# Attention with one keys buffer set and one queries buffer set, and softmax sums folded once before TensorE

### Which function is being tuned?

```python
q = (xm @ Wq + bq).reshape(B, S, NH, DH)      # B=2, S=2048, NH=16, DH=32
k = (xm @ Wk + bk).reshape(B, S, NH, DH)
v = (xm @ Wv + bv).reshape(B, S, NH, DH)
q = q / DH
w = jnp.einsum('bqhc,bkhc->bhqk', q, k)
w = softmax(w, axis=-1)
y = jnp.einsum('bhqk,bkhc->bqhc', w, v).reshape(B, S, H)
x = x + g_msa[:, None, :] * (y @ Wo + bo)
...                                            # then layer norm, W1, gelu, W2
```

### What does the change do?

Keys get eight buffers and queries three, used by maxima and scores alike: the keys of the next group of heads are loaded during the three iterations before, and the queries two iterations ahead. The maxima run 20 ahead of the scores instead of 12 (the lead grows in iteration 0), so the row of maxima is due at an earlier score. The second level of folding is gone: TensorE multiplies both folded quads of eight tiles by ones, eight products in one bank. The fold of a quad is issued between the two adds that follow it instead of straight after its own adds. The sums are due one pair of tiles later.

```diff
-LEAD, BEFORE = 12, 3
+EARLY_LEAD, LEAD, BEFORE = 12, 20, 3
...
+def maxima_issued(i, s):
+
+    scores = N_SC * i + s
+    return EARLY_LEAD + scores + min(scores, N_SC) * (LEAD - EARLY_LEAD) // N_SC
...
+def row_at(i, s):
+
+    return i + 1 < N_IT and maxima_issued(i, s) <= N_MAX * (i + 1) + BEFORE - 1 < maxima_issued(i, s + 1)
...
-    return (b - 8) // 4 if b >= 8 and b % 4 == 0 else None
+    return ((b - 9) // 4,) if b >= 9 and b % 4 == 1 else ()
...
-        first_sum = sb("first_sum", [P, 4, HPG, TOK])
-        second_sum = [sb("second_sum", [P, HPG, TOK]), late.wo]
+        half_sum = [sb(f"half_sum{n}", [P, HPG, TOK]) for n in range(3)]
+        first_sum = [sb(f"first_sum{n}", [P, HPG, TOK]) for n in range(2)]
+        second_sum = [sb("second_sum0", [P, HPG, TOK]), late.wo]
...
                 if i + 2 < N_IT:
                     if i:
-                        sp.wait_ge(m_done, ring.count["max", i, N_MAX - 1])
-                    load_qm(i + 2)
-                if i + 1 < N_IT:
-                    if i:
                         sp.wait_ge(s_done, N_SC * i)
-                    load_qs(i + 1)
-                for c in range(BPB - 1 if qt == BPB - 1 else BPB):
-                    if qt == BPB - 2 and more_groups:
-                        sp.wait_ge(m_done, ring.count["max", i + 1, HPG * TT * (c + 1) - 1])
-                        load_km(group + 1, c)
-                    if qt == BPB - 1 and more_groups:
-                        sp.wait_ge(s_done, N_SC * i + HPG * CHUNK * (c + 1))
-                        load_ks(group + 1, c)
-                        sp.wait_ge(av_done, NKT * i + CHUNK * (c + 1))
-                        load_v(group + 1, c)
-                if i + 1 < N_IT:
-                    load_row(i + 1)
+                    load_q(i + 2)
+                if more_groups:
+                    for c in ((0,), (1,), (2, 3), ())[qt]:
+                        load_keys(group + 1, c)
                 if qt == BPB - 1 and more_groups:
-                    c = BPB - 1
-                    sp.wait_ge(s_done, N_SC * (i + 1))
-                    load_ks(group + 1, c)
-                    sp.wait_ge(av_done, NKT * (i + 1))
-                    load_v(group + 1, c)
+                    next_v(i, 0)
+                    next_v(i, 1)
+                load_row(i + 1)
+                if qt == BPB - 1 and more_groups:
+                    next_v(i, 2)
+                    next_v(i, 3)
...
-            def fold_half(h):
-                pool.wait_ge(*quad_done(2 * h))
-                pool.wait_ge(*quad_done(2 * h + 1))
-                accumulate(first_home(2 * h), first_home(2 * h + 1)).then_inc(half_folded, 16)
...
             for c in range(N_QUADS):
+                if c < LAST_QUAD:
+                    first_free(c)
+                    first_pair(c, PAIR[0])
+                if 1 <= c <= LAST_QUAD:
+                    fold_quad(c - 1)
+                if c < LAST_QUAD:
+                    first_pair(c, PAIR[1])
                 if c % QPI == QPI - 2 and c // QPI >= 2:
                     normalise(c // QPI - 2)
-                if c < LAST_QUAD:
-                    first_pair(c)
-                if c % 2 == 0 and 0 < c <= LAST_QUAD:
-                    fold_half(c // 2 - 1)
                 second_pair(c)
-                if c < LAST_QUAD:
-                    fold_quad(c)
...
                 if u < LAST_HALF:
-                    pe.wait_ge(half_folded, 16 * (u + 1))
+                    pe.wait_ge(*quad_done(2 * u))
                     for h in range(HPG):
-                        last = add_up(u, h, first_home(2 * u)[:, h, :], True, True)
+                        add_up(u, h, first_home(2 * u)[:, h, :], True, False)
+                    pe.wait_ge(*quad_done(2 * u + 1))
+                    for h in range(HPG):
+                        last = add_up(u, h, first_home(2 * u + 1)[:, h, :], False, True)
```

More of the change, by code:

```diff
@@ L104, in __init__, with key_spaces, query_spaces @@
         self.neg_max_row = sb("neg_max_row", [HPG * TT, P], F32R)
-def maxima_spaces(sh, late):
-    return [*sh.space[1:3], *late.space[0:2]], [sh.space[0], late.space[2]]
+def key_spaces(sh, late):
+    return [*sh.space[1:3], *late.space[0:2], late.space[4]]
+def query_spaces(sh, late):
+    return [sh.space[0], *late.space[2:4]]
 def load_stacked(sp, dst, src, parts, group, tok, done):
@@ L147, in project @@
         xb = [t.plain for t in late.space[3:5]]
-        km_space, qm_space = maxima_spaces(sh, late)
-        km, qm = [t.parts for t in km_space], [t.parts for t in qm_space]
-        qs0, ks0 = late.space[3].parts, late.space[4].parts
+        km, qm = [t.parts for t in key_spaces(sh, late)], [t.parts for t in query_spaces(sh, late)]
         stats = sb("stats", [P, TT, 6])
@@ L198, in project @@
         LAST_RESULT = 8
-        EARLY = [(0, n) for n in range(N_MAX)] + [(1, 0), (1, 1), "row"] + [(1, n) for n in range(2, LEAD)]
+        EARLY = [(0, n) for n in range(N_MAX)] + [(1, 0), (1, 1), "row"] + [(1, n) for n in range(2, EARLY_LEAD)]
         EARLY_ROW = EARLY.index("row")
@@ L286, in _ @@
             store(NBLK - 1, NBLK // 2 - 1, 1, False)
-            sp.wait_ge(next_in, 16 * 7)
-            sp.wait_ge(ones_early, 1)
+            sp.wait_ge(next_in, 16)
+            sp.wait_ge(ones_early, BPB)
             for s in qk_stored:
@@ L317, in _ @@
                 root(k)
-            pool.wait_ge(t_done, KT * NBLK)
-            pool.memset(ks0[STACK:STACK + 1, :, :].bitcast(F32), 1.0).then_inc(ones_early, 1)
+                if k >= BPB:
+                    c = k - BPB
+                    if c < 2:
+                        pool.wait_ge(w_split[c + 1], 1)
+                    else:
+                        pool.wait_ge(c_done, 6)
+                    pool.wait_ge(rstd_ready, k + 1)
+                    pool.memset(km[c][STACK:STACK + 1, :, :].bitcast(F32), 1.0).then_inc(ones_early, 1)
+                    pool.wait_ge(ones_early, c + 1)
         @block.vector
@@ L613, in _, with maxima_at, due_sums @@
                 body(k, k % 2, k < NBLK - 1)
-def due_sum(b):
+def maxima_issued(i, s):
+    scores = N_SC * i + s
+    return EARLY_LEAD + scores + min(scores, N_SC) * (LEAD - EARLY_LEAD) // N_SC
+def maxima_at(i, s):
+    return [(1 + g // N_MAX, g % N_MAX) for g in range(maxima_issued(i, s), maxima_issued(i, s + 1)) if 1 + g // N_MAX < N_IT]
+def row_at(i, s):
+    return i + 1 < N_IT and maxima_issued(i, s) <= N_MAX * (i + 1) + BEFORE - 1 < maxima_issued(i, s + 1)
+def due_sums(b):
     if b >= N_BLOCKS - 3:
-        return LAST_HALF + b - (N_BLOCKS - 3)
-    return (b - 8) // 4 if b >= 8 and b % 4 == 0 else None
+        first = LAST_HALF + b - (N_BLOCKS - 3)
+        return (first - 1, first) if first == LAST_HALF else (first,)
+    return ((b - 9) // 4,) if b >= 9 and b % 4 == 1 else ()
 class MaxRing:
@@ L634, in __init__ @@
         for i in range(N_IT):
[L635 to L639, removed]
+            for s in range(N_SC):
+                uses += [("max", j, n) for j, n in maxima_at(i, s)]
+                if row_at(i, s):
                     uses.append(("row", i + 1))
                 b, within = divmod(N_SC * i + s, 2 * HPG)
-                if within == 2 * HPG - 1 and due_sum(b) is not None and due_sum(b) <= LAST_HALF:
-                    uses.append(("sum", due_sum(b)))
+                if within == 2 * HPG - 1:
+                    uses += [("sum", u) for u in due_sums(b) if u <= LAST_HALF]
         self.bank, self.count, self.free_after = {}, {}, {}
@@ L671, in sem @@
             return ctx.enter_context(nc.semaphore(name))
[L673 to L676, removed]
+        w1_space, x_space = key_spaces(sh, late)[0:BPB], query_spaces(sh, late)[2]
+        keys = [t.parts for t in key_spaces(sh, late)] + [sb(f"keys{c}", [STACK + 1, HPG, TOK], F32R) for c in range(BPB + 1, 2 * BPB)]
+        queries = [t.parts for t in query_spaces(sh, late)]
         vs = sb("vs", [P, NKT, P])
         probs = sb("probs", [P, RING, HPG, TOK])
-        first_sum = sb("first_sum", [P, 4, HPG, TOK])
-        second_sum = [sb("second_sum", [P, HPG, TOK]), late.wo]
+        half_sum = [sb(f"half_sum{n}", [P, HPG, TOK]) for n in range(3)]
+        first_sum = [sb(f"first_sum{n}", [P, HPG, TOK]) for n in range(2)]
+        second_sum = [sb("second_sum0", [P, HPG, TOK]), late.wo]
         part_max, neg_max, neg_max_row = late.part_max, late.neg_max, late.neg_max_row
@@ L692, in attend @@
         ring = MaxRing()
-        km_in = [sem(f"km_in{c}") for c in range(BPB)]
-        ks_in = [sem(f"ks_in{c}") for c in range(BPB)]
+        key_in = [sem(f"key_in{u}") for u in range(2 * BPB)]
         v_in = [sem(f"v_in{c}") for c in range(BPB)]
-        qm_in = [sem(f"qm_in{u}") for u in range(2)]
-        qs_in = [sem(f"qs_in{u}") for u in range(2)]
+        q_in = [sem(f"q_in{u}") for u in range(3)]
         row_in = [sem(f"row_in{u}") for u in range(2)]
@@ L702, in attend @@
```

(125 more changed lines are left out.)

20 lines of the change are left out of this document (5 added, 15 removed).

### Where does the old version spend its time?

One profiled execution on the slowest core, in us unless ns is written; L12 is line 12 of the kernel. 1 busy time (PEld: TensorE's weight loads), 2 busy tenths in 40 slices (PEclk: granted clock), 3 DMA queues, 4 the chain that ended last, 5 costly groups with the idle time before them and its releaser, 6 DMA issues. The chain is left out here.

```text
span 2950.9 us, 38105 instructions
## 1 busy us (share of the span) xinstructions
PE 2772.5 (94%) x13737; PEld 1798.9 (61%) x13737; DVE 1992.3 (68%) x3320; ACT 1355.8 (46%) x2537; POOL 1862.3 (63%) x1073
## 2 busy tenths in 40 slices
PE   7999998898998999898998998999699999999998
PEld 5777754454554455454454555454388888888887
DVE  5557686776777677686786777674566657656654
ACT  2222365665666566566665666666312211221211
POOL 1000287787788787787887887887455555555553
PEclk9999999999999999899999999999899999999999
DMA  6564689979979979979989989977401001101000
GB/s 229 195 191 166 175 166 203 199 155 204 198 163 205 209 160 207 193 162 204 194 169 200 196 169 205 194 158 169 157 15 43 29 15 43 43 1 43 29 15 15
DMA packets 171355, 419.58 MB, mean 142 GB/s; under 512 B 26596, under 2 KB 43552, under 8 KB 147360
## 3 DMA queue, kind: packets, MB, share of 16 engines
q0 software_dynamic: 26784, 195.05, 33.3%
q1 hardware_dynamic: 123036, 204.81, 25.5%
q10 hardware_dynamic: 21348, 17.28, 2.3%
HBM read 162.30 MB, written 58.97 MB: 75 GB/s over the span
## 5 line engine op out<-in xcount | busy, mean ns | idle before, releaser
L954 DVE TENSOR_REDUCE part_max<-m_bank 128x1 f32<-128x512 f32 x1972 | 1211.7, 681 | 440.3 <-PE m_bank L1038 439.8
L932 ACT ACTIVATE probs<-s_bank 128x512 f32<-128x512 f32 x2048 | 1043.5, 622 | 519.1 <-PE s_bank L1055 415.4
L821 POOL TENSOR_TENSOR first_sum<-probs 128x1024 f32<-128x1024 f32 x248 | 617.1, 2636 | 26.6 <-PE m_bank L1071 26.4
L1065 PE MATMUL y_bank<-probs,vs 128*32 128x512 f32 x4096 | 520.7, 628 | 0.0
L1055 PE MATMUL s_bank<-late_parts,ks 97*128 97x512 f32 x768 | 321.6, 419 | 50.1 <-ACT probs L932 49.9
L1055 PE MATMUL s_bank<-qs,ks 97*128 97x512 f32 x768 | 321.9, 422 | 40.6 <-ACT probs L932 40.6
L1428 ACT ACTIVATE h<-up_bank,vecs 128x512 f32<-128x512 f32 x128 | 88.0, 687 | 575.4 <-PE up_bank L1456 575.4
L834 POOL TENSOR_TENSOR second_sum<-probs 128x1024 f32<-128x1024 f32 x128 | 320.7, 2668 | 3.8 <-PE m_bank L1071 3.8
L834 POOL TENSOR_TENSOR wo<-probs 128x1024 f32<-128x1024 f32 x124 | 310.0, 2641 | 0.0
L1065 PEld LDWEIGHTS y_bank<-probs,vs 128*32 128x32 f32 x4096 | 110.7, 113 | 259.9 <-issue 147.6
L1055 PEld LDWEIGHTS s_bank<-late_parts,ks 97*128 97x128 f32 x768 | 147.0, 191 | 176.7 <-issue 85.8
(11 more groups left out here) (171 smaller groups left out, 4417.1 us busy)
## 6 DMA issues: line engine op xcount, KB each, us to landing
first_sum<-second_sum POOLq DMA_DIRECT2D x62, 1024.0 KB, 10.7
first_sum<-wo POOLq DMA_DIRECT2D x62, 1024.0 KB, 8.5
first_sum<-first_sum POOLq DMA_DIRECT2D x62, 1024.0 KB, 9.2
late_parts<-q_parts SPq DMA_DIRECT2D x96, 256.0 KB, 9.7
late_parts<-k_parts SPq DMA_DIRECT2D x72, 256.0 KB, 5.6
ks<-k_parts SPq DMA_DIRECT2D x72, 256.0 KB, 9.4
late_plain<-in_x SPq DMA_DIRECT2D x16, 1024.0 KB, 7.2
q_parts<-qk_out SPq DMA_DIRECT2D x32, 512.0 KB, 3.4
```

The costliest lines, as they stand in the source:

```text
L821: pool.tensor_tensor(first_home(c)[:, hs, :], probs[:, 4 * c % RING, hs, :], probs[:, (4 * c + 1) % RING, hs, :], ALU.add).then_inc(first_ ...
L932: act.activation(probs[:, tile % RING, h, :], s_bank[(HPG * tile + h) % 3][:, :], ACT.Exp).then_inc(p_done, 1)
L954: v.tensor_reduce(part_max[:, i % 2, hs, c:c + 1], m_bank[ring.bank["max", i, n]][:, :], AX.X, ALU.max).then_inc(m_taken, 1)
L1065: last = pe.matmul(y_bank[h * DH:(h + 1) * DH, :], vs[:, t, h * DH:(h + 1) * DH], probs[:, tile % RING, h, :], start=(t == 0), stop=(t == ...
```

### What were the times without the change?

| | |
|---|---|
| time, median of 3 (lowest, highest) | 2947.96 us (2946.68, 2952.16) |
| the profiled execution: its own time, its span | 2952.66 us, 2950.9 us |
| mean granted TensorE clock | 0.971 |
| busy share: PE, DVE, ACT, POOL | 94%, 68%, 46%, 63% |
| queue of GpSimd's accumulating DMAs, share of 16 engines | 33.3% |
| queue of SyncE's loads and stores, share of 16 engines | 25.5% |
| accumulating DMAs: 62 + 62 of quads, 62 of halves, each 1024 KB | median landing 10.7, 8.5, 9.2 us |
| one GpSimd add of two tile halves | 2.64 to 2.67 us |
| one row maximum on VectorE, 1972 in attention | 0.681 us |

### What did the forecast say?

TensorE was taken as attention's limit wherever nothing stalls: 32 iterations of 51.3 us make 1641 us, 100 us below 1742 us, giving 2848 us. With 25 to 35 us of stalls staying, it predicted 2879 us, range 2848 to 2932 us.

### Faster or slower?

New time over old: 0.9633, so faster.

| | before | changed |
|---|---|---|
| time, median | 2950.06 us | 2841.88 us |
| lowest, highest | 2946.68, 2953.68 us | 2838.19, 2842.80 us |
| profiled execution: time, span | 2952.66, 2950.9 us | 2842.80, 2840.9 us |
| mean granted TensorE clock | 0.971 | 0.990 |

The ratio is 0.9633, with a 95% interval of 0.9617 to 0.9649: 108 us faster.

The account below looks back on a forecast made before the run.

Parts of the forecast that it names:

- The main cause: GpSimd's DMA issue in attention: a half's fold waits for the quad fold to land, 76 waits, 170.7 us in all.
- The chain from GpSimd to TensorE: In attention, GpSimd's issue waits 170.7 us, then exponentials wait for its adds 87.3 us, and scores for exponentials 87.8 us.
- The traffic: Accumulating DMAs in attention: the change removes a third of their traffic; no separate time was given.
- Keys and row earlier: Start of scores: earlier keys and row of maxima should remove the few long stalls put down to issue; no size given.
- The added products: On TensorE, four heads' more ones products per eight tiles: 1.04 us, 62 times, 65 us in all.
- the stall-free iteration: TensorE in attention: 49.2 us for 64 scores before, 51.3 us after, so 32 iterations take 1641 us.
- 25 to 35 us of stalls: Stalls expected to stay in attention, at the start, the end and where GpSimd falls behind.
- The low end of the range: Whole kernel at 2848 us: attention's 32 stall-free iterations at 1641 us, 100 us below the 1742 us of before.

### Why the forecast had the cause and missed the size

**The main cause.** The time was lost to the second level of folding. It was a second accumulating DMA in series between GpSimd's adds and the sums that free its buffers, and GpSimd stood still, up to 8.3 us, until the first one had landed before it could issue the second. With the old double loads kept and only this level removed, the kernel took 2880.4 us, 69 us less than the 2949.4 us of before, although TensorE then runs eight more instructions (four products) for every eight tiles. With the new loads kept and the level put back, with its buffers and its order of work on GpSimd, it took 2917.6 us, 76 us more than the changed kernel, and GpSimd's wait of 173.2 us, ScalarE's wait for GpSimd of 86.2 us and TensorE's wait for ScalarE of 85.6 us all stood there again. Since the added products cost 57 us by a run without them, the level itself cost some 126 to 133 us.

**The chain from GpSimd to TensorE** was forecast and is right: the fold's wait, the full ring of probabilities, late exponentials, late scores, a lower clock. With the half's fold issued one pair of adds later, GpSimd's wait at its issues fell from 203 to 63 us (between 500 and 1950 us) and TensorE's wait for exponentials from 87.8 to 17.7 us. That alone was no gain, for the kernel still took 2942.1 us: TensorE now waited 72.3 us for rows of maxima, six of which landed 16 to 18 us after their issue, and 27.0 us for half folds.

One part of the chain is finer than forecast: a wait costs only what exceeds GpSimd's slack, and in the kernel before there is hardly any. Its timeline without waits for others, for one quad of tiles:

```profile
1051.66 5.03 POOL L821 TENSOR_TENSOR first_sum<-probs 128x1024 f32<-128x1024 f32 x2
1056.35 5.03 POOL L834 TENSOR_TENSOR wo<-probs 128x1024 f32<-128x1024 f32 x2
1061.99 0.88 POOL L838 DMA_DIRECT2D first_sum<-wo  x1 [0.62 <-POOL wo L834]
1062.60 5.05 POOL L821 TENSOR_TENSOR first_sum<-probs 128x1024 f32<-128x1024 f32 x2
```

A quad takes 10.9 us, so eight tiles, with the half's issue of 0.61 us and half a multiplication of 1.25 us, take an estimated 23.1 us, where TensorE needs 24.4 us. In the changed kernel a quad takes 10.0 us (four adds that start 2.35 us apart and an issue between them), eight tiles an estimated 20.6 us, where TensorE needs 25.2 us. There a third fold of 1024 KB with waits of 63.2 us at its issues, up to 5.0 us each, cost nothing. And with one level and the old loads GpSimd waited 179.5 us for its buffers and TensorE only 0.4 us for exponentials. How much of the gain comes from the wait that is gone and how much from the room that GpSimd gained was not separated.

**The traffic**, a third of the accumulating bytes, was named beside the wait as something that the change removes. It brought nothing: with that many bytes put back as a fold of a constant, the kernel took 2837.3 us, no more than the changed one.

**Keys and row earlier** were forecast to take away the long waits of scores. The waits went, and the new loads are worth 32 us with the old folding; with the new folding the difference is 38 us, which also holds the new buffers and GpSimd's new order. What scores waited for was the row of maxima: every one of these waits ends within 0.2 us of a row's landing. But the row helps by landing sooner after its issue (median 6.7 and 6.5 us before, 3.2 and 2.5 us in the changed kernel), not by being made earlier: with the maxima 12 ahead instead of 20 it landed after 1.8 us, the kernel took 2835.4 us, and no score waited. Whether the loads delayed it by their bytes or by their times was not separated.

**The added products** were put at 65 us, by 4.17 us for 32 instructions; they cost 57 us, 0.92 us a sum instead of 1.04.

**The step that failed** is the size of the stall-free iteration: "49.2 us" before and "51.3 us" after, where the runs show 48.8 and 50.5 us. The 49.2 us was read from 90 us with 117 scores in them, with all 90 us counted as work although TensorE was busy for only 89.1 of them; that alone is 0.5 us an iteration. (Scores also come in runs of eight with products by v in between, so such a count is off by some scores.) The copies of the row of maxima, one an iteration, give the true length. In the kernel before they lie at 939.0, 993.8, 1048.1, 1098.0, 1154.5, 1210.8 and 1270.0 us: 49.9 us for the shortest iteration and 59.2 for the longest. In the changed kernel they lie 50.5 us apart each time, from 1046.5 to 1298.9 us:

```profile
L966 DVE CAST neg_max_row<-m_bank x1: 269/269/269, 1046.5 to 1046.5; 16x128 fp32r<-16x128 f32 x1
```

```profile
L966 DVE CAST neg_max_row<-m_bank x1: 269/269/269, 1097.0 to 1097.0; 16x128 fp32r<-16x128 f32 x1
```

In the changed kernel without the added products, which makes as many as the kernel before, they lie 48.8 us apart over seven iterations, from 925.5 to 1266.8 us:

```profile
L966 DVE CAST neg_max_row<-m_bank x1: 267/267/267, 1071.8 to 1071.8; 16x128 fp32r<-16x128 f32 x1
```

```profile
L966 DVE CAST neg_max_row<-m_bank x1: 267/267/267, 1120.5 to 1120.5; 16x128 fp32r<-16x128 f32 x1
```

So 32 iterations need 1616 us where 1641 were forecast: about 15 us of it by the 49.2, about 11 us by the price of the products. A second term was too large as well: 25 to 35 us of stalls were expected to stay (31 in the sum), and between 350 us and the end of the stage near 1982 us only some 16 us are left. Together that is some 41 us. The time came out 37 us below 2879 us, the rest being mostly that the forecast started from 2948 us while its rows are of an execution of 2952.7 us. The low end of the range, 2848 us, was the sum with no stalls left, built on the same 51.3 us, and so the range could not hold the time.

### What carries over to other kernels?

When an engine's queue carries both the work and a DMA issue that waits for an earlier DMA to land, and the engine has almost no slack, that wait can stop the whole pipeline; giving the second step to an engine that pays a known price without a wait (57 us here) can be worth twice its price. Test it by putting the level back and by putting only its bytes back: the first cost 76 us here, the second nothing. Look at what a wait "for issue" ends with: here it was a small DMA's landing, which no row of waits names. Read the floor of an iteration from an event that comes once an iteration, over several iterations, and never from a count in a window; an error of 0.5 us in it was worth 15 us.

### What did the runs show of the hardware?

A DMA of 8 KB, the row of maxima, landed 1.8 to 17.8 us after its issue, by what else was moving. Its median landings, one for each of the two tiles that it goes to in a profile, with the DMA share between 500 and 1950 us: 6.7 and 6.5 us in the kernel before (0.90), 7.2 and 6.8 us with one level of folding and the old loads (0.76), 2.5 and 2.3 us with two levels and the new loads (0.78), 5.8 and 5.8 us with the new loads and the added fold (0.82), 3.2 and 2.5 us in the changed kernel (0.61), 1.8 and 1.8 us in it with the maxima 12 ahead (0.61). So the share alone does not set it; what does was not separated.

On GpSimd an add can be recorded longer without holding up what comes next. The changed kernel, GpSimd's timeline:

```profile
1039.21 2.37 POOL L829 TENSOR_TENSOR half_sum<-probs 128x1024 f32<-128x1024 f32 x1 [0.95 <-ACT probs L934]
1041.52 0.88 POOL L844 DMA_DIRECT2D first_sum<-wo  x1
1042.13 2.71 POOL L829 TENSOR_TENSOR half_sum<-probs 128x1024 f32<-128x1024 f32 x1
1044.48 1.59 POOL L854 TENSOR_TENSOR y_buf<-y_buf,inv 128x512 f32<-128x512 f32 x1
```

The same add takes 2.37 us ahead of the issue of a fold and 2.71 us behind it, but the issue starts 2.31 us after the first and the multiplication 2.35 us after the second. The issue itself holds the queue for 0.61 us. So a mean of 2.6 us an add is not what an add costs in a row of adds; those start 2.35 us apart. GpSimd's spans in a profile are rough, and no run measured this by itself.
